# Expert products in f16 halves between two attentions, and a scratch store in 24 pieces

## The edit

The eight f32 expert matrices are kept as two f16 halves, high and low, scaled by 2048, and the first block's normalised rows are split likewise into `xsplit`. Each expert product becomes three f16 passes (high by high, high by low, low by high) into one bank. ScalarE writes the high half of the weights and VectorE the low one at the end of the first attention; GpSimd makes both halves of the rows between its select operations. The loops of the stage over pairs of batches are written out batch by batch, so the contexts are turned from where they lie and are no longer copied. The blank rows are stored by 24 transfers of three tiles each, one in each of the groups 4 to 27 of the first attention, after that group's shift row.

```diff
+OUT_SCALE = 2048.0
+HALVES = ((0, 0), (0, 1), (1, 0))
...
         ew = big[:, 4096:5120].rearrange("p (e d) -> p e d", e=E)
-        ewT = big[:, 5120:6144].rearrange("p (e d) -> p e d", e=E)
+        ewT = big[:, 5120:6144].bitcast(F16).rearrange("p (s e d) -> p s e d", s=2, e=E)
...
                     weights_in(w_rows[:, 0:2 * F].rearrange("p (n f) -> p n f", f=P), io["shared_up"][0], io["shared_down"][0], w_in)
-                    sp.wait_ge(cleared, 5)
-                    sp.dma_start(rows.ap().rearrange("(k p) w -> p k w", p=P)[:, :, 0:ROW - 1],
-                                 blank.unsqueeze(1).broadcast_to((P, SLOT_TILES, ROW - 1))).then_inc(d_blank, 16)
                 shift(0)
...
                             stack(b + 1, i)
+                    if l == 0 and NG <= G < NG + SLOT_TILES // 3:
+                        if G == NG:
+                            sp.wait_ge(cleared, 5)
+                        few = slice(3 * (G - NG), 3 * (G - NG) + 3)
+                        sp.dma_start(rows.ap().rearrange("(k p) w -> p k w", p=P)[:, few, 0:ROW - 1],
+                                     blank.unsqueeze(1).broadcast_to((P, 3, ROW - 1))).then_inc(d_blank, 16)
...
                 last.then_inc(a["sel_ok"], 1)
+                b, step = divmod(n // (NI[0] // 2) - 2 * NG, 5)
+                if 0 <= b < B and n % (NI[0] // 2) == 0 and step < 2:
+                    cols = slice(b * S, (b + 1) * S)
+                    pool.wait_ge(xnT_ok[0], b + 1)
+                    if step == 0:
+                        gp.tensor_copy(xsplit[:, 0, cols], xnT[:, cols]).then_inc(x0_ok, 1)
+                    else:
+                        pool.wait_ge(x0_ok, 2 * b + 1)
+                        gp.tensor_tensor(xsplit[:, 1, cols], xnT[:, cols], xsplit[:, 0, cols], ALU.subtract).then_inc(x0_ok, 1)
...
                 if b == 0:
-                    pool.wait_ge(d_blank, 32)
+                    pool.wait_ge(d_blank, 16 * (1 + SLOT_TILES // 3))
...
                     for i in range(4):
                         e = 4 * half + i
-                        nc.scalar.activation(ewT[:, e, :], m0[:, i * P:(i + 1) * P], ACT.Copy,
+                        nc.scalar.activation(ewT[:, 0, e, :], m0[:, i * P:(i + 1) * P], ACT.Copy,
                                              scale=cnt[:, e:e + 1]).then_inc(ewT_ok, 1)
...
-            def out_scalar(b, half):
+            for b in range(B):
                 act.wait_ge(ct_ps, b + 1)
                 nc.scalar.activation(av_s[:, :], m0[:, :], ACT.Copy).then_inc(ctT_ok, 1)
                 act.wait_ge(op_ps, b + 1)
-                nc.scalar.activation(qk_f[:, half, :], banks[6], ACT.Identity, bias=bsum[:, :]).then_inc(acc0_ok, 1)
-
-            with act.Fori(0, B // 2) as t:
-                for half in range(2):
-                    out_scalar(2 * t + half, half)
+                nc.scalar.activation(qk_f[:, b % 2, :], banks[6], ACT.Identity, bias=bsum[:, :], scale=OUT_SCALE
+                                     ).then_inc(acc0_ok, 1)
...
                     gating.link(vec.reduce_sum(cnt[:, :], src, AX.X))
-                    gating.link(vec.tensor_scalar(cnt[:, :], cnt[:, :], 1.0 / (2 * TOKENS), None, ALU.mult))
+                    gating.link(vec.tensor_scalar(cnt[:, :], cnt[:, :], OUT_SCALE / (2 * TOKENS), None, ALU.mult))
 
                     gating.link(vec.scalar_tensor_tensor(nb[:, :], cnt[:, :], -1.0, eb[:, :], ALU.mult, ALU.mult))
                     gating.link(vec.reduce_sum(bsum[:, :], nb[:, :], AX.X))
-                    gating.link(vec.tensor_tensor(bsum[:, :], bo[:, :], bsum[:, :], ALU.subtract))
-                    vec.tensor_tensor(bsum[:, :], m0[:, NT * E:NT * E + 1], bsum[:, :], ALU.add).then_inc(cnt_ok, 1)
+                    gating.link(vec.scalar_tensor_tensor(bsum[:, :], bo[:, :], OUT_SCALE, bsum[:, :], ALU.mult, ALU.subtract))
+                    vec.scalar_tensor_tensor(bsum[:, :], m0[:, NT * E:NT * E + 1], OUT_SCALE, bsum[:, :], ALU.mult, ALU.add
+                                             ).then_inc(cnt_ok, 1)
+                elif what in ("weights0", "weights1"):
+                    dve.wait_ge(ewT_ok, 4 * int(what[-1]) + 4)
+                    for i in range(4):
+                        e = 4 * int(what[-1]) + i
+                        vec.scalar_tensor_tensor(ewT[:, 1, e, :], m0[:, i * P:(i + 1) * P], cnt[:, e:e + 1], ewT[:, 0, e, :],
+                                                 ALU.mult, ALU.subtract).then_inc(ewT_lo_ok, 1)
...
@@ -1170,6 +1188,8 @@
                             part_lo(what[1], "qk".index(what[0]), m0[:, :])
                         elif what[0] == "counts":
                             gates(0, "shares")
+                        elif what[0].startswith("weights"):
+                            gates(0, what[0])
...
-            def contexts_out(b, half):
-                if not (isinstance(b, int) and b < 2):
-                    dve.wait_ge(ct_ps, b - 1)
-                vec.tensor_copy(xts[half], context[:, bass.ds(b * KB, KB), :]).then_inc(ctile_ok, 1)
-
             def stream_add(b):
                 dve.wait_ge(yT_ps, b + 1)
-                dst = x[:, bass.ds(b * KB, KB), :]
-                vec.tensor_tensor(dst, dst, banks[4].rearrange("p (t d) -> p t d", t=KB), ALU.add
-                                  ).then_inc(x1_ok, 1)
-
-            def out_pair(t, first, last):
-                for half in range(2):
-                    b = 2 * t + half
-                    if not (last and half == 1):
-                        contexts_out(b + 1, 1 - half)
-                    dve.wait_ge(acc0_ok, b + 1)
-                    acc = qk_f[:, half, :]
-                    for e in range(E):
-                        dve.wait_ge(ff_ps, E * b + e + 1)
-                        vec.scalar_tensor_tensor(acc, banks[e % 4], nb[:, e:e + 1], acc, ALU.max, ALU.add
-                                                 ).then_inc(acc_ok, 1)
-                        if e == 3 and not (first and half == 0):
-                            stream_add(b - 1)
-                        dve.wait_ge(acc_ok, E * b + e + 1)
-
-            contexts_out(0, 0)
-            out_pair(0, True, False)
-            with dve.Fori(1, B // 2 - 1) as t:
-                out_pair(t, False, False)
-            out_pair(B // 2 - 1, False, True)
+                here = x[:, b * KB:(b + 1) * KB, :]
+                vec.scalar_tensor_tensor(here, banks[4].rearrange("p (t d) -> p t d", t=KB), 1.0 / OUT_SCALE, here,
+                                         ALU.mult, ALU.add).then_inc(x1_ok, 1)
+
+            for b in range(B):
+                dve.wait_ge(acc0_ok, b + 1)
+                acc = qk_f[:, b % 2, :]
+                for e in range(E):
+                    dve.wait_ge(ff_ps, E * b + e + 1)
+                    vec.scalar_tensor_tensor(acc, banks[e % 4], nb[:, e:e + 1], acc, ALU.max, ALU.add).then_inc(acc_ok, 1)
+                    if e == 3 and b > 0:
+                        stream_add(b - 1)
+                    dve.wait_ge(acc_ok, E * b + e + 1)
             stream_add(B - 1)
...
                             last = transpose(m0[:, i * P:(i + 1) * P], ew[:, 4 * half + i, :], ident[:, :])
                         last.then_inc(ewT_ps, 1)
-                        taken[0] = (ewT_ok, 4 * (half + 1))
+                        taken[0] = (ewT_lo_ok, 4 * (half + 1))
...
-            def turn_out(b, half):
-
-                pe.wait_ge(ctile_ok, b + 1)
-                if not (isinstance(b, int) and b == 0):
+            def turn_out(b):
+                if b > 0:
                     pe.wait_ge(ctT_ok, b)
                 for i in range(KB):
-                    last = transpose(m0[:, i * P:(i + 1) * P], xts[half][:, i, :], ident[:, :])
+                    last = transpose(m0[:, i * P:(i + 1) * P], context[:, KB * b + i, :], ident[:, :])
                 last.then_inc(ct_ps, 1)
 
             def project(b):
                 pe.wait_ge(ctT_ok, b + 1)
-                if not (isinstance(b, int) and b == 0):
+                if b > 0:
                     pe.wait_ge(acc0_ok, b)
                 mm(banks[6], wout[:, :], av_s[:, :], start=True, stop=True).then_inc(op_ps, 1)
 
-            def turn_back(b, half):
+            def turn_back(b):
                 pe.wait_ge(acc_ok, E * b + E)
-                if not (isinstance(b, int) and b == 0):
+                if b > 0:
                     pe.wait_ge(x1_ok, b)
                 for i in range(KB):
-                    last = transpose(banks[4][:, i * P:(i + 1) * P], qk_f[:, half, i * P:(i + 1) * P], ident[:, :])
+                    last = transpose(banks[4][:, i * P:(i + 1) * P], qk_f[:, b % 2, i * P:(i + 1) * P], ident[:, :])
                 last.then_inc(yT_ps, 1)
 
-            def out_pair(t, first, last):
-                for half in range(2):
-                    b = 2 * t + half
-                    for e in range(E):
-                        if not (first and half == 0 and e < 4):
```

(46 more changed lines are left out.)

## The program it belongs to

```python
xn = _layernorm(x, axis=-1)
x = x + _L0_attn_ref(xn, ...) + _L0_ffn_ref(xn, ...)
xn = _layernorm(x, axis=-1)
x = x + _L1_attn_ref(xn, ...) + _L1_ffn_ref(xn, ...)
...
# _L0_attn_ref ends with
context = jnp.einsum('bhts,bshd->bthd', attention, v)
out = context.reshape(B, S, E) @ Wout + bout
# _L0_ffn_ref
gate = jnp.einsum('bsd,ed->bse', x, gate_w) + gate_b
_, idx = jax.lax.top_k(gate, TOP_K)
counts = jnp.zeros((E,), dtype=x.dtype).at[idx.reshape(-1)].add(1.0)
expert_out = jax.nn.relu(jnp.einsum('bsd,ehd->bseh', x, expert_w) + expert_b)
out = jnp.einsum('bseh,e->bsh', expert_out, counts) / total
# _L1_ffn_ref: a shared expert for all tokens, and for each token the two best of 8 routed experts
```

## Where the time went without the edit

| what | value |
|---|---|
| median of 3 runs | 1260.81 us (1258.52 to 1261.6) |
| the profiled execution, own time | 1259.81 us |
| its span in the trace | 1258.0 us |
| PE / DVE / ACT / POOL busy, share of the span | 86% / 72% / 61% / 33% |
| blank store: KB, us from issue to landing | 4644.0, 32.7 |
| granted TensorE clock, 34 to 90 us | 0.50 |
| granted TensorE clock, 425 to 483 us | 1.00 |

### Profiler output for the unedited kernel

The page is one execution under the profiler, slowest core; times in us unless marked ns, Lnnn a source line. Parts: engine busy times, 40 slices in busy tenths (PEclk is TensorE's granted clock), DMA queues, the critical chain, the costliest instruction groups (busy, mean ns, idle before and its releaser), DMA issues.

```text
span 1258.0 us, 23121 instructions
## 1 busy us (share of the span) xinstructions
PE 1078.2 (86%) x8386; PEld 457.5 (36%) x8386; DVE 899.6 (72%) x1414; ACT 769.0 (61%) x1134; POOL 416.9 (33%) x627
## 2 busy tenths in 40 slices
PE   2668888888876996649889999999999999999995
PEld 1513333233322443522223222232322224677764
DVE  4457667776673788297888888888888752677777
ACT  1136656665645113355658888888888667677764
POOL 2013333332324930210024544243434230244454
PEclk9559999998988997557889999999999999999998
DMA  6941071101101511110030403121212123122217
GB/s 164 195 61 36 26 61 60 60 27 35 60 2 34 167 67 62 55 34 2 6 88 16 112 19 102 28 84 43 72 39 77 35 76 102 29 69 69 69 50 201
DMA packets 95420, 81.68 MB, mean 65 GB/s; under 512 B 21072, under 2 KB 87888, under 8 KB 95312
## 3 DMA queue, kind: packets, MB, share of 16 engines
q1 hardware_dynamic: 76304, 70.12, 21.0%
q0 software_dynamic: 4352, 8.99, 2.1%
q10 hardware_dynamic: 14656, 1.11, 1.4%
HBM read 37.84 MB, written 33.69 MB: 57 GB/s over the span
## 4 chain that ended last, share of the span: by engine, by line
PE 67%; DVE 23%; issue 4%; ACT 3%; DMA 2%; ACTq 1%; SPq 0%; DVEq 0%; POOL 0%
PE av L1544 15%; DVE mx L1106 12%; PE ring L1510 9%; PE ring L1462 6%; PE ring L1498 5%; PE ring L1634 4%; PE ring L1701 4%; PE misc L1406 3%; PE ring L1710 3%; PE ring L1722 2%; PE misc L1363 2%; PE av L1349 2%; DMA qst<-mrow 2%; DVE parts L1057 2%; PE misc L1389 2%
## 5 line engine op out<-in xcount | busy, mean ns | idle before, releaser
L1106 DVE TENSOR_REDUCE mx<-ring 128x2 f32<-128x1024 f32 (+2 forms) x448 | 504.4, 1146 | 147.5 <-PE ring L1462 144.9
L834 ACT ACTIVATE probs<-ring 128x1024 f32<-128x1024 f32 (+1 forms) x448 | 427.7, 963 | 231.3 <-PE ring L1498 121.2
L1544 PE MATMUL av<-probs,wx 128*32 128x512 f32 (+3 forms) x2048 | 240.2, 554 | 3.0 <-ACT av_s L704 1.9
L1498 PE MATMUL ring<-qst,kst 32*128 32x512 f16 (+3 forms) x1024 | 172.6, 356 | 66.0 <-DVE mx L1106 55.9
L514 POOL TENSOR_SCALAR_AFFINE_SELECT probs<-probs 128x256 f32<-128x256 f32 x256 | 101.4, 408 | 292.0 <-ACT probs L834 290.9
L1462 PE MATMUL ring<-kst,qst 32*128 32x128 f16 (+3 forms) x1408 | 170.4, 312 | 3.7 <-DVE mx L1106 3.5
L1510 PE MATMUL ring<-lp,fold 128*64 128x512 f16 x1024 | 164.6, 402 | 0.0
L1462 PEld LDWEIGHTS ring<-kst,qst 32*128 32x128 f16 x1408 | 52.3, 94 | 208.2 <-issue 168.1
L619 POOL DMA_INDIRECT routed_y<-pw,probs x72 | 69.7, 968 | 99.9 <-DVE pw L1298 97.8
L599 POOL TENSOR_TENSOR big<-big,lp_hi 128x512 f16<-128x512 f32 x32 | 37.3, 1165 | 172.3 <-ACT lp_hi L749 172.3
L1498 PEld LDWEIGHTS ring<-qst,kst 32*128 32x128 f16 x1024 | 43.5, 92 | 122.6 <-DVE mx L1106 100.3
(11 more groups left out here) (216 smaller groups left out, 1548.3 us busy)
## 6 DMA issues: line engine op xcount, KB each, us to landing
qk_parts<-parts SPq DMA_DIRECT2D x48, 256.0 KB, 2.7
qst<-qk_parts SPq DMA_DIRECT2D x64, 128.0 KB, 2.6
kst<-qk_parts SPq DMA_DIRECT2D x64, 128.0 KB, 2.6
probs<-slot_rows SPq DMA_DIRECT2D x36, 130.0 KB
slot_rows<-w_rows SPq DMA_DIRECT2D x1, 4644.0 KB, 32.7
weight_halves<-lp SPq DMA_DIRECT2D x8, 512.0 KB, 3.0
lp<-lp_hi SPq DMA_DIRECT2D x16, 256.0 KB, 3.8
lp<-big SPq DMA_DIRECT2D x16, 256.0 KB, 4.4
```

The lines of the kernel that those rows point to most:

```text
L834: nc.scalar.activation(dst, src, ACT.Exp, scale=1.0 / (QK_SCALE * QK_SCALE)).then_inc(a["exp_ok"], 1)
L1106: vec.tensor_reduce(dst, src, AX.X, ALU.max).then_inc(a["m_ok"], 1)
L1498: return mm(pair[:, h, to], kst[rows[h], i, k], qst[rows[h], i, q], **flags)
L1544: mm(av[32 * j:32 * j + 32, q:q + width], vexp[:, b % 2, kb, HG * g + j, :], t[:, h, at:at + width], start=quad == 0, stop=quad == NI[l] / ...
```

## On the chip

Change in run time: -1.7%.

The changed kernel takes 1236.22 us (median of 4 runs, 1232.36 to 1237.99), beside 1259.66 us for the kernel before (4 runs). The ratio is 0.983, 95% interval 0.9803 to 0.9858: faster by 1.7%, with the whole interval under 1. Repeated in a later comparison (6 runs beside 17 of the kernel before), the same kernel gave 1239.75 us against 1254.52 us, ratio 0.9876 (0.9833 to 0.9919). The kernel before itself has medians of 1254.52, 1259.66 and 1261.37 us in the three comparisons of this document, so times of different comparisons are set beside each other by their ratio to it.

A forecast was written before the change was run, and what follows sets the result against it. The prediction took TensorE's wait for the first shift row and its pace between the attentions as the bounds: 1260.8 - 6.5 (wait) - 12 (stage) - 1.5 (first context copy) + 1.5 (added operations) = 1242 us, range 1234 to 1250.

The forecast's parts named there:

- The start: Ahead of the first attention's first score product: TensorE's 6.84 us wait for the shift row nearly vanishes, about 6.5 us off.
- the small stores issued later: In the first attention: they share the queue with shifts issued a group ahead, so nothing was counted for them.
- The stage: Between the attentions: a batch falls from 8.60 to 7.1 us, 8 x 1.5 = 12 us off.
- The estimate of the f16 pass: Expert products between the attentions: 0.214 us per 512-column pass, 0.64 us for three, against 0.86 us per f32 product.
- the addition of 0.2 us a batch for two engines near their limit: Between the attentions: TensorE and VectorE each need 6.9 us a batch, so 7.1 us was taken.
- VectorE as tight as TensorE: Between the attentions: four additions of 0.78 us each and 0.68 us for the stream, 6.9 us a batch.
- The context copies: At the start of the stage: the copy of the contexts before the first turn goes, another 1.5 us off.
- What was added: In the first attention: sixteen operations on GpSimd and eight small ones on VectorE near its end, 1.5 us allowed.
- The sum: Whole kernel: 1260.8 - 6.5 - 12 - 1.5 + 1.5 = 1242 us.
- The rival: Between the attentions: passes at 0.379 us or TensorE at half clock, kernel about 1271 us; chance of slower 0.03.

## Looking back

### Why the prediction was right, and where its terms were off

**The main cause.** The kernel became faster because TensorE set the pace of the stage between the attentions, and three f16 passes take it less time than one f32 product. An f16 pass of 512 columns followed the last at 0.216 us, so a product took 0.65 us instead of 0.86 us, and a batch 6.91 us instead of 8.60 us. The stage fell from 75.34 to 62.47 us in the traces, 12.87 of the 21.8 us gained. With the f32 products put back and the splits for the halves left out, the stage took 75.04 us again and the kernel 1253.3 us, a ratio to the kernel before of 0.9934 where the whole change had 0.983 and, repeated, 0.9876.

**The second cause.** In the kernel before, a 4 KB shift row queued behind a store of 4644 KB, and TensorE stood still for 6.84 us ahead of its first score product. With the store split into 24 and issued later the product started at 71.42 us instead of 77.98 us. With the single store put back it started at 78.22 us after a wait of 6.52 us. The Trainium skill, DMA: Bandwidth & Descriptors, section "Queues, rings and completion order", says that on each DMA engine descriptors are consumed in the order of their ring. This case's traces agree: the first shift row took 12.10 us from its issue behind the store and landed 0.13 us after it, and with the store out of its way TensorE did not wait for it. No run tells this order apart from the load of the store on the engines.

**The start.** Forecast 6.5 us, traced 6.56 us. By the runs this small term could not be pinned down. The store split alone in the kernel before gave 3.5 us, with an interval of the ratio (0.9951 to 1.0002) that reaches past 1. The changed kernel with the single store put back had a ratio to the kernel before of 0.9896, against 0.983 and 0.9876 without it, which makes some 8 or 2.5 us. Both are blurred by half-clock dips in the first attention: the one trace with the store put back had five groups (a group is four heads of one sequence) of 12.4 us where most take 9.3 or 9.6 us. That the early store causes such dips is not shown. The mean clock was the same in 12 runs of the kernel before with the store split (0.9148) as in 17 with the single one (0.9146). For the small stores issued later the forecast counted nothing, and the traces bear that out: after the first, waits of score products for a shift row in the first attention were 1.4 us in all in the changed kernel and 1.5 us in the kernel before.

**The stage.** Forecast 7.1 us a batch and 12 us in all, with 1.5 us more for the first copy of the contexts; measured 6.91 us a batch and 12.87 us for both. The estimate of the f16 pass, 0.214 us, was taken from the difference between a record's length and the distance between records, and came within 1% of the 0.216 us measured. The Trainium skill, TensorE: Matmul & The Clock Gate, section "Single matmul latency", gives (398 + N) / 2.4 ns for a single bf16 matmul of 128 by 128 weights at the full clock, 379 ns for 512 columns, and its section "Back-to-back issue gap" an isolated distance of N / 2.4 + 2.5 ns, 216 ns; both agree with the f16 records of 379 ns and the 0.216 us here. The same section's figure for a sustained stream, about 131 ns at 512 columns, does not hold in this kernel: twelve passes in a row took 2.75 us. The step that was off was the addition of 0.2 us a batch for two engines near their limit. There was no such loss: TensorE's own sum is 24 x 0.216 + 0.86 + 2 x 0.43 = 6.9 us, and it ran without a wait.

**VectorE as tight as TensorE.** Forecast 6.9 us a batch for VectorE. This held but for 0.14 us, and it is what makes the third part of the change, the removal of the context copies, count. With one f16 pass of three left out a batch still took 6.76 us, VectorE's own time. So the change moved the stage to within 0.15 us a batch of the next limit.

**The context copies.** Forecast 1.5 us for the first copy alone. This step failed as it was put. In the f32 form, copies away and loops written out, the stage was 0.3 us shorter (75.04 against 75.34 us), less than the 1.6 us by which three traces of the changed stage differ. The earlier start fell into TensorE's time at half clock: a mean of 0.56 in the first 6.5 us and 0.91 in the next 6, where the kernel before had 0.51 in its first 6.4 us, part of them idle, and 1.00 after. In the f16 form the same copies put back lengthened it by 6.0 us, from 62.47 to 68.48 us, because VectorE had no room left: its rows show no wait, and TensorE waits for it. So the price of the copies depends on which engine sets the pace.

**What was added.** Forecast 1.5 us for the splits on GpSimd and VectorE. They cost nothing that can be seen: the first attention took 323.49, 324.40, 325.74 and 325.94 us in four traces with them, and 324.57, 325.02 and 327.60 us in three without. GpSimd was busy for 117.92 of the 325.94 us in the changed kernel. A fifth trace with the splits, that with the single store, took 333.93 us; it has the lowest mean clock in the first attention, 0.89, and a second wait for a shift row of 3.04 us.

**The sum.** Forecast 1242 us; measured 1236.22 us in the first comparison and 1239.75 us in the second. The forecast took 18.5 us off. By the medians 23.4 us came off in the first comparison and 14.8 us in the second, so the forecast lies between them; the first pair of traces shows 21.8 us. Of the 3.3 us between, 1.5 us is the allowance for what was added, 1.66 us the shorter attention and 0.71 us the rest behind the stage; such differences also stand between traces of equal stretches. The stage gave 0.6 us less than the 13.5 us forecast for it: its batches were 1.5 us faster in all than forecast, and 2.1 us came short elsewhere, among it the first copy's 1.5 us. That the stage's total came so close is in part luck, as these two errors cancel. The rival, passes at their record's 0.379 us or a stage at half clock, did not occur: passes followed each other at 0.216 us and the granted clock was 1.00 from 418 to 455 us, though 0.52 in the first 6.6 us of the stage.

### What to carry to other kernels

When a product is made cheaper, add up the next engine's work per step too: here VectorE stood at 6.76 us under TensorE's 6.91 us, and copies that had cost under 1 us in all would have taken back 6.0 of the stage's 12.87 us. Look at what is issued on a queue ahead of a small transfer that an engine waits for, for a store that nobody needs for hundreds of us can stand in front of 4 KB. And price a term of a few us from landmarks in the traces where the medians of one kernel spread by more than that.

### What the hardware showed beyond what was expected

The spread of one kernel's time went with its mean granted clock: 1247.59 us at 0.922 and 1266.47 us at 0.906 are the same program. The traces show short dips to 1.2 GHz in the first attention, in four to eight of its groups, each adding 1.2 to 2.8 us to a group of 9.3 or 9.6 us. They fell on different groups from trace to trace, often four groups apart, and no trace here shows what decides between a dip and none.
